# Window attention rebuilt around 32x64 score tiles and un-normalised weights in a two-stage image kernel

### Which function is being tuned?

```
# layer 0, per image; windows of 49 tokens after a roll by (-3, -3)
win  = windows(roll(ln(x) * w1 + b1))               # 64 windows x 49 x 96
q, k, v = split(win @ qkv_w.T + qkv_b); q *= 8 ** -0.5
attn = softmax(q @ k.T + bias[head] + mask[window]) # 12 heads, 49 x 49
xres = x + unroll(attn @ v @ proj_w.T + proj_b)
y    = xres + gelu(ln(xres) @ fc1.T + b) @ fc2.T + b2
# layer 1, per image
Xn = (y - mean(y)) * rsqrt(var(y) + eps) * gamma + beta
Q, K, V = split(w_in @ Xn)                          # 96 x 3136 each
A = sum_pixels(cos(K) * V)
out = w_out @ (A * cos(Q)) + b_out + y
```

### Which lines change?

Attention goes by quads of windows, two to a strip. Scores of four windows come from sixteen products (`attend`), each with 32 rows of one head group and 49 queries of one window, three heads of keys wide, on a 32x64 part of the array; four banks hold a quad, in a layout padded to 64 columns a head in `s_b`. Bias, maximum, shift and exponential take a whole quad. The weights are transposed as they are (24 transposes a strip, as before). Values are projected token-major by 16 products a strip into `vtok`, whose ninth column is one, so that the 96 value products of a strip (`weighted_values`, 49 x 49 by 49 x 9) give sums as well; `normed_outputs` divides by them, and four transposes a strip bring the result to channels. `kex` shrinks from six copies to three and is built by ACT from PSUM. The layer norms subtract the mean on DVE and multiply on POOL. The rolled columns are made by the DMAs: `x` is loaded twice a strip and `out` stored in two pieces, 53 and 3 columns wide, and stage B loads `y` a second time, straight into `ob`.

```diff
-            def load(t, e):
...
+            def load_strip(t, e, dst, done):
                 img, s2 = held(t // NW), (t // 2) % (NW // 2)
                 rows = held(s2 * (2 * WS) + (WS * e + SHIFT))
-                wrap = held(((t // 2 + 1) % (NW // 2)) * (2 * WS))
-                if due(3 * (t - 1)):
-                    sp.wait_ge(xs_staged, 3 * (t - 1))
                 if e == 0:
-                    sp.dma_start(xl[:, 0], x[img, :, bass.ds(rows, WS), :]
-                                 ).then_inc(x_loaded[0], 16)
+                    parts = [(0, WS, rows)]
                 else:
-                    k = WS - SHIFT
-                    sp.dma_start(xl[:, 1, 0:k], x[img, :, bass.ds(rows, k), :]
-                                 ).then_inc(x_loaded[1], 16)
-                    sp.dma_start(xl[:, 1, k:WS], x[img, :, bass.ds(wrap, SHIFT), :]
-                                 ).then_inc(x_loaded[1], 16)
-            load(0, 0)
-            load(1, 1)
+                    parts = [(0, K_, rows), (K_, WS, held(((t // 2 + 1) % (NW // 2)) * (2 * WS)))]
+                for a, b, row in parts:
+                    sp.dma_start(dst[:, e, a:b, 0:HW - SHIFT], x[img, :, bass.ds(row, b - a), SHIFT:HW]
+                                 ).then_inc(done[e], 16)
+                    sp.dma_start(dst[:, e, a:b, HW - SHIFT:HW], x[img, :, bass.ds(row, b - a), 0:SHIFT]
+                                 ).then_inc(done[e], 16)
...
+                            sp.dma_start(out[img, :, to:to + z - a, SHIFT:HW], ob[:, buf, a:z, 0:HW - SHIFT]
                                          ).then_inc(out_stored[buf][place], 16)
-                        else:
-                            sp.dma_start(out[img, :, row + SHIFT:HW, :], ob[:, buf, row:row + kk, :]
+                            sp.dma_start(out[img, :, to:to + z - a, 0:SHIFT], ob[:, buf, a:z, HW - SHIFT:HW]
...
+                    sp.dma_start(ob[:, b].rearrange("c i k -> c (i k)"), y[img]).then_inc(ob_loaded[b], 16)
...
-            def softmax_weights(n, i):
-                if due(n + 1):
-                    pool.wait_ge(recip, n + 1)
-                nc.gpsimd.tensor_tensor(s_b[:, i], s_b[:, i], rec[:, i].unsqueeze(2).to_broadcast([PR, NH, Q]),
-                                        ALU.mult).then_inc(softmaxed, 1)
...
+            def normalised(xt, rs, centred, rstd, applied, k):
+                pool.wait_ge(centred, k + 1)
+                pool.wait_ge(rstd, k + 1)
+                nc.gpsimd.tensor_tensor(xt[:], xt[:], rs[:].unsqueeze(2).to_broadcast([BT, PAIRS, C]), ALU.mult
+                                        ).then_inc(applied, 1)
+            def shift(n, a):
+                pool.wait_ge(rowmax, n + 1)
+                rows = s_b[:, a].rearrange("p u h k -> p (u h) k")[:, :, 0:Q]
+                nc.gpsimd.tensor_tensor(rows, rows, mx[:, a].unsqueeze(2).to_broadcast([PR, 2 * NH, Q]),
+                                        ALU.subtract).then_inc(shifted, 1)
...
-                        nc.gpsimd.tensor_tensor(kex[:, 1 - e, KH:HG],
...
+                nc.vector.tensor_tensor(xt[:], ps[0:BT, bank, 0:PAIRS * C].rearrange("p (a c) -> p a c", a=PAIRS),
+                                        mv[:, :, 0:1].to_broadcast([BT, PAIRS, C]), ALU.subtract).then_inc(centred, 1)
...
-                nc.vector.tensor_reduce(den[:, i], s_b[:, i], AX.X, ALU.add).then_inc(summed, 1)
...
+                nc.vector.tensor_tensor(
+                    s_b[:, a].rearrange("p u (i j) k -> p (u i) j k", j=NJ)[:, :, :, 0:Q],
+                    ps[0:PR, 0:NJ, 0:2 * SP_].rearrange("p j (i k) -> p i j k", k=Q),
+                    bm.rearrange("p (i j) k -> p i j k", j=NJ), ALU.add).then_inc(biased, 1)
...
+            def normed_outputs(n):
+                dve.wait_ge(pv, 2 * (n + 1))
+                if due(n):
+                    dve.wait_ge(ao_normed, n)
+                cols = ps[0:PR, BV:BV + 2, 0:2 * HG * VD].rearrange("p t (i d) -> p t i d", d=VD)
+                for rows in (slice(0, Q), slice(ODD, PR)):
+                    ins = nc.vector.reciprocal(rec[rows], cols[rows, :, :, HD])
+                ins.then_inc(recip, 1)
+                dve.wait_ge(recip, n + 1)
+                if due(n):
+                    dve.wait_ge(ao_tr, n)
+                nc.vector.tensor_tensor(
+                    ao_t[:].rearrange("p u (i t d) -> p t (u i) d", t=2, d=HD), cols[:, :, :, 0:HD],
+                    rec[:].unsqueeze(3).to_broadcast([PR, 2, 2 * HG, HD]), ALU.mult).then_inc(ao_normed, 1)
...
+                nc.vector.scalar_tensor_tensor(strip, ps[0:C, B1, 0:TOK], vecs[:, BO2:BO2 + 1], strip,
+                                               ALU.add, ALU.add).then_inc(b_out, 1)
...
-                            nc.vector.tensor_tensor(kex[:, 1 - e, 0:KH],
...
+            def transposed(n, u):
+                act.wait_ge(probs_tr, 2 * n + u + 1)
+                if due(2 * (n - 1) + u + 1):
+                    act.wait_ge(pv, 2 * (n - 1) + u + 1)
+                nc.scalar.copy(
+                    pts[:, u],
+                    ps[0:PR, 2 * u:2 * u + 2, 0:HP * PT_].rearrange("k b (c q) -> k b c q", q=ODD)[:, :, :, 0:Q]
+                ).then_inc(probs_t_ready, 1)
...
+                        ins = nc.scalar.activation(kex[:, 1 - e, h], ps[:, BB, 0:TOK], ACT.Copy, scale=kmask[:, h:h + 1])
...
-                            nc.scalar.activation(to, frm, ACT.Identity, bias=vecs[:, BO:BO + 1]).then_inc(ob_filled, 1)
...
+            def attend(n, a, e):
+                if due(2 * (n - 1)):
+                    pe.wait_ge(probs_t_ready, 2 * (n - 1))
+                for u in range(2):
+                    for w in range(2):
+                        win_ = (a * PAIRS + 2 * u + w) * Q
+                        for j in range(NJ):
+                            rows = slice(32 * j, 32 * j + 32)
+                            ins = nc.tensor.matmul(ps[w * ODD:w * ODD + Q, j, u * SP_:(u + 1) * SP_],
+                                                   qch[rows, e, win_:win_ + Q], kex[rows, e, :, win_:win_ + Q],
+                                                   start=True, stop=True)
+                ins.then_inc(scores, 1)
+            def transposed_probs(n, a, more):
+                pe.wait_ge(probs, n + 1)
+                if more:
+                    pe.wait_ge(biased, n + 2)
+                elif due(2 * n):
+                    pe.wait_ge(probs_t_ready, 2 * n)
+                for u in range(2):
+                    for p in range(HG):
+                        ins = nc.tensor.transpose(
+                            ps[0:PR, 2 * u + p // HP, p % HP * PT_:p % HP * PT_ + PR],
+                            s_b[:, a, u].rearrange("p h k -> p (h k)")[:, 2 * p * ODD:2 * p * ODD + PR],
+                            ident[0:PR, 0:PR])
+                    ins.then_inc(probs_tr, 1)
+            def weighted_values(n, a, e):
+                if due(n):
+                    pe.wait_ge(ao_ready, n)
+                for u in range(2):
+                    pe.wait_ge(probs_t_ready, 2 * n + u + 1)
+                    pe.sem_inc(pe_passed, 1)
+                    win_ = a * PAIRS + 2 * u
+                    for p in range(HG):
+                        at = (u * HG + p % HP * 2 + p // HP) * VD
+                        for t in range(2):
+                            for w in range(2):
+                                k = slice(t * ODD, t * ODD + Q)
+                                ins = nc.tensor.matmul(ps[w * ODD:w * ODD + Q, BV + t, at:at + VD],
+                                                       pts[k, u, p // HP, 2 * (p % HP) + w],
+                                                       vtok[k, e, win_ + w, p], start=True, stop=True)
+                    ins.then_inc(pv, 1)
+            def to_output_channels(n):
+                pe.wait_ge(ao_normed, n + 1)
+                for u in range(2):
+                    ins = nc.tensor.transpose(ps[0:C, BV, AO_COL + u * PT_:AO_COL + u * PT_ + PR], ao_t[:, u],
+                                              ident[0:PR, 0:PR])
+                ins.then_inc(ao_tr, 1)
...
+                    attend(2 * g, 0, e)
+                    to_channels(BA, xt2, xh2_tr)
+                            ins = nc.tensor.matmul(ps[t * ODD:t * ODD + Q, BX, w * GC:(w + 1) * GC],
+                                                   xh[0:C + 1, w * Q:(w + 1) * Q],
+                                                   wv[0:C + 1, t].rearrange("c p d -> c (p d)"), start=True, stop=True)
+                    ins.then_inc(v_proj, 1)
+                    to_tokens(BB, xl[:, 1 - e], ln1_tok)
+                    transposed_probs(2 * r + 1, 1, live(g, STRIPS))
+                    mlp_up(0, BA)
+                    mlp_up(1, BB)
+                    weighted_values(2 * r + 1, 1, 1 - e)
+                    mlp_up(2, BA)
+                    to_output_channels(2 * r + 1)
+                    to_channels(BX, xt1, xh_tr)
+                    attend(2 * g + 1, 1, e)
```

(151 more changed lines are left out.)

601 lines of the change are left out of this document (191 added, 410 removed).

### What does the profiler show before the change?

One profiled execution on the slowest core, in us unless ns is written; L12 is line 12 of the kernel. 1 busy time (PEld: TensorE's weight loads), 2 busy tenths in 40 slices (PEclk: granted clock), 3 DMA queues, 4 the chain that ended last, 5 costly groups with the idle time before them and its releaser, 6 DMA issues.

```text
span 3146.2 us, 70859 instructions
## 1 busy us (share of the span) xinstructions
PE 2982.7 (95%) x20872; PEld 1903.6 (61%) x20872; DVE 2610.8 (83%) x6649; ACT 2351.3 (75%) x4990; POOL 2307.3 (73%) x2088
## 2 busy tenths in 40 slices
PE   5999999999999999999999999999999979999997
PEld 3566666666656666666665656666666646777776
DVE  5888888888888888888888888888888856787874
ACT  3888888888888888888888888888888855666662
POOL 5777777777777777777777777777777746777773
PEclk9999999999999999999999999999999987999997
DMA  1000000000000000000000000000000111323221
GB/s 25 15 15 15 15 15 15 15 15 15 15 15 15 15 16 16 17 16 15 15 15 15 15 15 15 15 15 15 15 15 15 26 39 41 77 67 81 68 68 45
DMA packets 60009, 78.69 MB, mean 25 GB/s; under 512 B 13306, under 2 KB 58428, under 8 KB 58428
## 3 DMA queue, kind: packets, MB, share of 16 engines
q1 hardware_dynamic: 59452, 78.06, 9.4%
q0 software_dynamic: 512, 0.08, 0.1%
HBM read 39.53 MB, written 38.54 MB: 25 GB/s over the span
## 4 chain that ended last, share of the span: by engine, by line
POOL 39%; issue 21%; DVE 21%; PE 17%; SPq 1%; ACT 1%; POOLq 0%; DVEq 0%; DMA 0%; ACTq 0%
POOL kex L363 13%; POOL s_b L349 9%; POOL s_b L369 9%; PE ps L1037 8%; DVE xt L473 7%; POOL rs L343 5%; DVE mx L498 4%; DVE den L481 3%; DVE s_b L493 3%; PE ps L1005 3%; PE ps L995 3%; DVE xo L542 2%; PE ps L1014 2%; POOL ve L341 1%; SPq L274 1%
## 5 line engine op out<-in xcount | busy, mean ns | idle before, releaser
L349 POOL TENSOR_TENSOR s_b<-s_b,rec 113x588 f32<-113x588 f32 x512 | 600.5, 1173 | 530.5 <-DVE rec L484 530.5
L878 PE MATMUL ps<-kex,qbd 128*113 128x294 f32 x2048 | 607.8, 418 | 72.1 <-POOL kex L363 67.9
L369 POOL TENSOR_TENSOR s_b<-s_b,mx 113x588 f32<-113x588 f32 x512 | 599.1, 1170 | 44.2 <-DVE mx L498 44.2
L878 PEld LDWEIGHTS ps<-kex,qbd 128*113 128x113 f32 x2048 | 332.8, 177 | 267.5 <-issue 171.6
L481 DVE TENSOR_REDUCE den<-s_b 113x12 f32<-113x588 f32 x512 | 387.8, 757 | 93.0 <-ACT s_b L673 93.0
L673 ACT ACTIVATE s_b<-s_b 113x588 f32<-113x588 f32 x512 | 356.7, 697 | 93.7 <-POOL s_b L369 90.5
L363 POOL TENSOR_TENSOR kex<-kch,mask 128x1176 f32<-128x1176 f32 x128 | 419.9, 3280 | 6.4 <-ACT kch L784 6.4
L919 PE MATMUL ps<-ident,s_b 113*98 113x113 f32 x3072 | 389.9, 263 | 6.8 <-POOL s_b L349 6.4
L749 ACT COPY pts<-ps 98x588 f32<-98x588 f32 x512 | 332.5, 649 | 84.1 <-PE ps L936 76.8
L919 PEld LDWEIGHTS ps<-ident,s_b 113*98 113x98 f32 x3072 | 302.9, 127 | 143.9 <-POOL s_b L349 119.4
L498 DVE TENSOR_REDUCE mx<-s_b 113x12 f32<-113x588 f32 x512 | 377.2, 737 | 8.9
(11 more groups left out here) (115 smaller groups left out, 5658.6 us busy)
## 6 DMA issues: line engine op xcount, KB each, us to landing
y_scratch<-xo SPq DMA_DIRECT2D x128, 147.0 KB, 1.9
xi<-y_scratch SPq DMA_DIRECT2D x16, 1176.0 KB, 7.4
out<-ob SPq DMA_DIRECT2D x112, 147.0 KB, 1.9
xl<-x SPq DMA_DIRECT2D x64, 147.0 KB, 2.2
xl<-x SPq DMA_DIRECT2D x64, 84.0 KB, 1.9
xl<-x SPq DMA_DIRECT2D x64, 63.0 KB, 1.9
out<-ob SPq DMA_DIRECT2D x16, 84.0 KB, 1.7
out<-ob SPq DMA_DIRECT2D x16, 63.0 KB, 1.6
```

Of the source, the lines that this page charges most:

```text
L349: nc.gpsimd.tensor_tensor(s_b[:, i], s_b[:, i], rec[:, i].unsqueeze(2).to_broadcast([PR, NH, Q]), ALU.mult).then_inc(softmaxed, 1)
L369: nc.gpsimd.tensor_tensor(s_b[:, i], s_b[:, i], mx[:, i].unsqueeze(2).to_broadcast([PR, NH, Q]), ALU.subtract).then_inc(shifted, 1)
L878: ins = nc.tensor.matmul(ps[0:PR, S0 + w % 2, 0:KT], qbd[:, e, w], kex[:, e, :, w * Q:(w + 1) * Q], start=True, stop=True)
```

### How long did it take before?

| quantity | before |
|---|---|
| median of 3 executions | 3135.91 us (3134.16 to 3137.1) |
| profiled execution, its span | 3146.2 us |
| PE busy | 2982.7 us, 95% (20872 matmuls) |
| PE weight loads busy | 1903.6 us, 61% |
| DVE busy | 2610.8 us, 83% |
| ACT busy | 2351.3 us, 75% |
| POOL busy | 2307.3 us, 73% |
| chain that ended last | POOL 39%, issue 21%, DVE 21%, PE 17% |
| DMA packets, data | 60009, 78.69 MB |

### What did the forecast say?

Stage A was taken as bound by POOL's chain of waits and a nearly full PE, afterwards by PE: -3.3 + 2.1 - 1.0 = -2.2 us a strip, 280 us over 128 strips; stage B unchanged; 3136 - 280 = 2855 us, range 2660 to 3090.

### Did it help?

Change in run time: +6.5%.

The changed kernel takes 3345.07 us (median of 3, 3322.18 to 3347.48) against 3135.91 us: 1.0645 times as long, 95% interval 1.0599 to 1.0692. The forecast was 2855 us. Ratios with an interval are estimated from fast executions alone (one that is over 1.5% above the fastest of its kernel is left out), and can differ by some 0.5% from the quotient of two medians.

The account below looks back on a forecast made before the run.

Parts of the forecast that it names:

- PE work falls by 2.2 us a strip: Stage A, PE: score products -3.3, value products +2.1, projections, output product and transposes -1.0, together -2.2 us a strip.
- The score products: Stage A, PE: 16 at 0.295 us, 4.7 us a strip, become 32 taking 1.4 us, -3.3 us.
- The value products: Stage A, PE: from 48 to 96 a strip at 0.045 us each, 2.2 to 4.3 us, +2.1 us.
- the remaining terms: Stage A, PE: token-major values without eight transposes and one output product fewer save 1.5 us, four new transposes take 0.5: -1.0.
- Thus 2.2 us a strip come off the time, 280 us: Stage A: PE's saving of 2.2 us a strip shortens the time over 128 strips, by 280 us.
- Vector engines fall to 13 us a strip or less, and PE with its waits sets the pace: Stage A: all three vector engines at about 13 us a strip or less, so PE and its waits set the pace.
- Stage B does not change, since 1.9 us of small packets fit a slice: Stage B: 1344 store packets at 22 ns take 1.9 us of a 3.86 us slice; no change in time.
- The strongest way to slower: Stage A: tiny products at 0.08 us, not 0.045, some 4.5 us a strip more, 3430 us; slower in all 0.09.
- The milder form: Stage B: stores at 60 ns a packet hold it at 5 us a slice, +146 us; slower in all 0.09.

### Why was the prediction wrong?

The kernel got slower by 209 us because of stage B, +177 us of the profiled time: PE ran there at a mean granted clock of 0.66 between 2700 and 3100 us, where it had 1.00. The change loads `y` a second time and stores the output in small pieces. Both slow the load of the next image into `xi`, from 7.4 to 12.7 us; DVE wants it after 10.6 us and waits up to 2.3 us, PE waits for DVE up to 2.5 us, and behind such gaps it works at 1.2 GHz, at 7.36 us a slice and not 3.86. PE stood at half clock for about 440 us of stage B, where it had been about 80 us; half of the difference, about 180 us, is the loss. With nothing but the second load issued three slices later, stage B took 581 us and not 764 (587 before), and the kernel 3184.6 us. With nothing but whole rows stored it took 583 us (one execution). The Trainium skill (TensorE: Matmul & The Clock Gate, HAM oscillation — how this bites in real kernels) tells of this pattern, bursts of matmuls with waits for DMA between them, after which the next burst starts cold; the trace agrees in kind, with a gap of 2.40 us and products that take 3.86 us behind it and 2.11 us ahead of it, though PE here was busy for 97% of the stretch and not in bursts.

Against the forecast of 2855 us the larger miss is in stage A: 280 us were to be gained there and 20 us were lost.

- "PE work falls by 2.2 us a strip" (a strip is one of 128 steps of stage A): right in size, and by luck. It fell from 18.9 to 16.5 us. The score products went as forecast, from 4.7 to 1.5 us (eight and 32 products a strip; the 16 counted before were records). The value products were miscounted and mispriced: they are 24 a strip before and 96 after, not 48 and 96, since a float32 product leaves two records, and a record of the small ones costs 0.014 us, not 0.045. They take 2.7 us a strip where 4.3 were given, 1.6 us better than forecast; the remaining terms together came out about 1.3 us worse, and the two misses nearly cancel.
- "Thus 2.2 us a strip come off the time, 280 us": this step failed. PE's idle time was priced at nothing. It rose from 0.6 to 2.2 us a strip. 1.0 us of that ends on exponentials that stand behind a table load of 1.28 us on ACT, 0.7 us on the copy of the queries (`qch`) and 0.3 us on the normed outputs (`ao_t`). With Exp in place of Gelu, so that no table is loaded, and the second load moved, the first of these waits was gone and stage A ended at 2468.3 us, against 2603.4 us with the load moved alone; the same stage A ended between 2553.0 and 2603.4 us in four kernels, so the table loads cost 85 to 135 us. That the longer softmax of a quad makes the other waits is likely, since its shift takes POOL 2.19 us where that of a pair took 1.17 us, but no run shows it.
- The clock of stage A was not thought of. 63 of 127 strips took 20.2 us or more and held some 3 us at half clock, where the others took about 18.7; the mean is (2579.4 - 111.2) / 127 = 19.4 us, so the clock cost 0.7 us a strip, 90 us, an estimate. Seven extra products put into PE's waits brought stage A from 2579.4 to 2509.8 us, 43 to 94 us below the four kernels without them. With those and the later load the kernel took 3094.1 us, 0.983 times the one before. In round terms stage A is 2.4 us a strip less work, 1.6 more waiting and 0.7 of half clock, and hence no gain.
- "Vector engines fall to 13 us a strip or less, and PE with its waits sets the pace": right; in fifteen short strips DVE was busy for 11.5 us of each, ACT for 12.6 and POOL for 8.4, and the chain that ended last is PE for 64%, POOL for 1%, where POOL had 39%.
- "Stage B does not change, since 1.9 us of small packets fit a slice": this step failed too, and it is what made the kernel slower than before. The packets cost 0.437 x 16 x 600 / 149018 = 28 ns of an engine each, near the 22 ns given, and the queues were busy under half of the time. A mean share says nothing of the moment: the two loads come at once, at the start of an image, and DVE wants the first part of one of them two slices later.
- The strongest way to slower was taken to be tiny products at 0.08 us. A record of them cost 0.014 us, 0.028 a product. The milder form, stores that hold stage B at 5 us a slice, named the right place and part of the cause, but as a steady price, not as a gap that costs the clock.

### What carries over to other kernels?

Ask of every new transfer whose load it meets, and what waits for that load in a fixed order: the mean share of the DMA engines hides it. Where PE is full at the full clock, a new gap of 2 us on it is priced with what PE does behind the gap, at half clock, not with the gap. When work is taken off an engine that is nearly full, count the waits that its idle time will turn into, strip by strip, before the saving is written into the sum; and count products and records apart.

### What did the runs show of the hardware?

The half clock outlasted its cause. After the gap that ended at 2862.7 us PE ran at 0.50 until about 2960 us, though it was never idle (the granted clock is the third number from the end of each line):

```profile
2856.00:2860.00 4.00, 4.00 (x30) 2.81 (x28) 1.68 (x4) 1.86 (x5) 3.04 (x4) 1.00 1.07 129
2860.00:2864.00 4.00, 1.52 (x10) 1.08 (x9) 4.00 (x9) 1.05 (x3) 3.12 (x4) 0.75 0.57 50
2864.00:2868.00 4.00, 4.00 (x21) 3.26 (x20) 2.44 (x7) 0.00 (x0) 0.30 (x1) 0.50 0.00 0
2940.00:2956.00 16.00, 16.00 (x65) 10.99 (x66) 6.81 (x16) 3.44 (x8) 6.90 (x9) 0.50 0.23 34
2960.00:2964.00 4.00, 4.00 (x28) 2.71 (x27) 1.84 (x3) 1.07 (x3) 1.62 (x3) 0.88 1.00 251
```

In the kernel with whole rows stored, eleven waits of PE for the next slice, of up to 1.1 us, cost no clock. All nine waits of 2.40 to 2.48 us in stage B of the changed kernel and of the one with the extra products were followed by half clock, for 3 us the shortest time and 120 us the longest. Length alone does not decide: in the changed kernel a wait of 1.37 us that ended at 2679.5 us was followed by half clock until about 2777 us, while in the kernel with the extra products waits of 1.39 and 1.38 us were followed by none. What property of a gap decides was not tried, nor what ends the half clock.

Value products of 49 x 49 by 49 x 9 came at 14 ns a record, where the larger ones of before, 98 x 32 by 98 x 98, came at 45 ns; a float32 product of either kind leaves two records.

Work added to PE made the kernel faster: seven products of 128 columns a strip, put where it waited, took stage A from 2579.4 to 2509.8 us.
